# A decoder layer on eight cores: fetches in quarters and halves, a reordered ramp, and a second normalisation over three tiles and one

## The chip, the cores and the metric

The program runs on the 8 cores of one Trainium2 chip. The metric is the time of one execution, in microseconds on the device, of the slowest core. Each core has five engines that run their own instruction streams and meet at semaphores: TensorE (PE, matmuls and transposes), VectorE (DVE), ScalarE (ACT), GpSimd (POOL), and SyncE (SP), which here issues every large DMA.

## The reference

One decoder layer over a batch of 4 items with 512 tokens of 512 features each, in three residual steps:

```
x = x + attn(layernorm(x))     # Mamba-2: in_proj (512 -> 2368), causal conv of 4 taps, silu,
                               #   scan over 64 heads of 16 and a state of 128, gate, rms norm, out_proj
x = x + xattn(layernorm(x))    # two smooth-quant linears; batch item b is "expert" b:
    s  = sqrt(max(amax_x, EPS) / max(amax_w, EPS))     # amax over tokens / over rows, per input feature
    xs, ws = x / s, w * s                              # scales per row, round to -127..127, matmul
    h = smooth_quant_linear(x, gate_up_w);  a = silu(gate) * up;  out = smooth_quant_linear(a, down_w)
x = x + ffn(x)  # 8 experts of 1024, softmax router, top-p weights (0.9), all experts computed
```

The per-feature maximum `amax_x` of the second step runs over all 512 tokens of an item, so nothing of the quantisation can start before all four tiles of 128 tokens are normalised.

## The kernel before

Two cores share a batch item. Each does all 512 tokens of it in the first two steps, and its own 256 tokens in the experts. Four tiles of 128 tokens (`TT` = 4). The program is written by hand as one instruction stream an engine with explicit semaphores; no planner orders anything, and the order in the code is the order on the engine.

**Start (0 to 43.7 us on the slowest core).** SP fetches x (L405), then in_proj's weights by five groups of columns (L408, the first of 320 columns, the others of 512, 1 MB each, in f32 into `room`), and out_proj's weights by tiles of 128 rows (`wout_in`, L413, 256 KB each, two buffers). The decays of the scan come out of running sums per token: they are written to DRAM (`cums_out`, L416) and read back spread over the partitions (`cums_in`, L423: four transfers of 32 partitions, the *quarters*, two buffers for four groups). The per-head end decays go the same way (`spread`, L447, read back by `decays_in`, L427, as `et`).

**The turn loop (43.7 to 170 us).** `TURN` counts i from -1 to 8. Units of four heads flow through it: POOL takes differences of the sums (L578), ACT a Relu and an Exp of them (L727, L728), DVE masks them (L937), SP copies the masked blocks onto the diagonal blocks of a zeroed tile by eight DMAs of 64 KB a turn (L484, the *placements*; each unit after the third waits for the PE that read its buffer), and PE multiplies with them (L1466, `ind`). Beside that run in_proj's later groups (the bf16 split of their weights on ACT L632 and DVE L864, `win_split`), the convolution (ACT L675 first tap `conv_in`, DVE L890 the other taps, ACT L684 silu `conv_out`), the gate (ACT L721), the carried state (POOL L557, DVE L954 and L957, PE L1438), the sums over parts (DVE L1012 to L1024) and the split of out_proj's weights (ACT L743, DVE L1035). In turn 3 SP fetches x again for the residual (`xc`, L468, 1 MB), and in turn 6 the first expert weights (L438). These fetches stand ahead of their turn's placements on SP.

**Second normalisation and the two linears (170 to 231 us).** DVE takes the row maxima of the weights (`weight_rows(lin)`, L1045), splits expert weights (`first_low`, L944), adds the residual per tile (L1058, out_proj's PSUM bank by the inverse root `rs`), takes mean and variance (L1069, L1073), the inverse root (`root_of`, `refined`: ACT takes Ln and Exp at L652 and L653, DVE a Newton step at L846 to L849), normalises (L1078), and, after PE has transposed a tile (L1480), takes the per-feature maxima (`largest_z`, L1064). The maximum over the tiles (L1114) starts the quantisation.

**Experts (231 us to the end).** PE-bound, streamed weights.

## Time and profile before

| | us |
|---|---|
| median of 3 runs (lowest, highest) | 488.84 (488.31, 490.39) |
| the profiled execution, its own time | 489.11 |
| span of its slowest core, from first to last instruction | 487.6 |
| spans of the eight cores | 481.4 to 487.6 |
| PE busy in that span | 436.1 (89%) |
| DVE, ACT, POOL busy | 339.2, 242.6, 89.1 |

All rows are of the slowest core, core 7, unless a line says otherwise, and times count from the first instruction of that core. The profiled execution lies 0.27 us above the median. A row's idle time in brackets is that of the engine ahead of the instruction, with what released it; "x4" counts instructions.

### The profile page before, as it was taken

How to read it: one execution, taken by the hardware profiler on the slowest of the kernel's cores; microseconds unless marked ns; L12 is line 12 of the kernel's file. 1: busy time of each engine (PE TensorE's matmuls, PEld its weight loads, DVE VectorE, ACT ScalarE, POOL GpSimd, SP SyncE). 2: the span in 40 equal slices, each digit the busy share in tenths (PEclk: the TensorE clock that was granted, in tenths of full speed). 3: DMA queues.
4: the chain of work that ended last, by engine and by line, in shares of the span. 5: the costliest groups of instructions: out<-in, count | busy, mean ns of one | idle time of the engine just before them, and what ended most of it. 6: DMA issues, size and time to landing. Idle time of an engine off the chain costs nothing.

```text
span 487.6 us, 9465 instructions; the slowest of 8 cores (481.4 to 487.6 us)
## 1 busy us (share of the span) xinstructions
PE 436.1 (89%) x3298; PEld 303.6 (62%) x3298; DVE 339.2 (70%) x512; ACT 242.6 (50%) x325; POOL 89.1 (18%) x100
## 2 busy tenths in 40 slices
PE   0798999999999935757999999999999999999997
PEld 0565665566664524333885885867858778587683
DVE  3677989989877879786386686573875838838131
ACT  1569556565543425652475554463553636636020
POOL 5456444545421003012600000000000000000000
PEclk9998899999999966757999999999999999999999
DMA  5976757453477922010698478475584765843001
GB/s 122 295 206 156 128 146 170 104 173 94 103 150 231 307 96 87 1 44 1 194 284 252 136 202 278 138 218 201 177 271 135 231 226 139 272 115 125 2 1 43
DMA packets 59775, 76.23 MB, mean 156 GB/s; under 512 B 6544, under 2 KB 43920, under 8 KB 59344
## 3 DMA queue, kind: packets, MB, share of 16 engines
q1 hardware_dynamic: 58576, 75.51, 53.8%
q8 instruction: 27, 0.44, 0.4%
q10 hardware_dynamic: 1152, 0.12, 0.2%
q14 instruction: 20, 0.16, 0.1%
HBM read 70.50 MB, written 0.92 MB: 146 GB/s over the span
## 4 chain that ended last, share of the span: by engine, by line
PE 63%; DVE 12%; issue 7%; ACT 6%; DMA 6%; SPq 2%; POOL 2%; DVEq 1%; POOLq 0%; ACTq 0%
PE ps L1310 18%; PE ps L1312 18%; PE ps L1311 18%; PE ps L1466 3%; DMA spread_c<-in_upT 2%; SPq L484 2%; DMA room<-decays 1%; DMA spread_c<-cums 1%; PE ps L1553 1%; DMA cums<-worka 1%; DVE win L944 1%; DVE wsc L1140 1%; PE ps L1453 1%; PE ps L1450 1%; PE ps L1535 1%
## 5 line engine op out<-in xcount | busy, mean ns | idle before, releaser
L1310 PE MATMUL ps<-bT,win 128*128 128x256 bf16 x256 | 70.1, 274 | 0.1
L1312 PE MATMUL ps<-bT,win 128*128 128x256 bf16 x256 | 70.1, 274 | 0.0
L1311 PE MATMUL ps<-cT,win 128*128 128x256 bf16 x256 | 70.1, 274 | 0.0
L1310 PE MATMUL ps<-bT,worka 128*128 128x256 bf16 x256 | 69.8, 273 | 0.0
L1311 PE MATMUL ps<-cT,worka 128*128 128x256 bf16 x256 | 69.8, 273 | 0.0
L1312 PE MATMUL ps<-bT,workb 128*128 128x256 bf16 x256 | 69.8, 273 | 0.0
L1290 DVE TENSOR_TENSOR gs<-cacc,ps 128x512 f32<-128x512 f32 x32 | 21.8, 681 | 56.6 <-ACT cacc L825 56.4
L825 ACT ACTIVATE cacc<-ps 128x512 f32<-128x512 f32 x32 | 18.8, 588 | 64.0 <-PE ps L1312 64.0
L817 ACT ACTIVATE xn<-gs 128x512 bf16<-128x512 f32 x32 | 20.1, 629 | 59.0 <-DVE gs L1290 56.7
L1293 DVE TENSOR_TENSOR spread_c<-gs,xn 128x512 bf16<-128x512 f32 x32 | 22.7, 708 | 27.0 <-ACT xn L817 27.0
L1273 DVE TENSOR_TENSOR workb<-room,worka 128x1024 bf16<-128x1024 f32 x32 | 37.4, 1221 | 2.8 <-ACT worka L647 2.8
L1466 PE MATMUL ps<-room,worka 128*32 128x128 f32 x512 | 31.3, 412 | 1.1 <-DMA room<-decays 1.1
L647 ACT ACTIVATE worka<-room 128x1024 bf16<-128x1024 f32 x32 | 31.4, 1040 | 0.0
L1273 DVE TENSOR_TENSOR win<-room,win 128x1024 bf16<-128x1024 f32 x24 | 28.1, 1220 | 2.3 <-ACT win L647 2.3
L647 ACT ACTIVATE win<-room 128x1024 bf16<-128x1024 f32 x28 | 27.6, 1041 | 2.3 <-DMA room<-in_gateT 2.3
L1310 PE MATMUL ps<-xn,win 128*128 128x512 bf16 x72 | 28.4, 394 | 0.4 <-ACT gs L721 0.4
L1311 PE MATMUL ps<-xn,win 128*128 128x512 bf16 x72 | 28.1, 390 | 0.0
L1312 PE MATMUL ps<-xn,win 128*128 128x512 bf16 x72 | 28.1, 390 | 0.0
L1310 PEld LDWEIGHTS ps<-bT,win 128*128 128x128 bf16 x256 | 25.2, 99 | 4.3 <-issue 1.0
L1311 PEld LDWEIGHTS ps<-cT,win 128*128 128x128 bf16 x256 | 25.2, 98 | 3.3
L1310 PEld LDWEIGHTS ps<-bT,worka 128*128 128x128 bf16 x256 | 25.1, 98 | 3.3
L1311 PEld LDWEIGHTS ps<-cT,worka 128*128 128x128 bf16 x256 | 25.0, 98 | 3.3
(274 smaller groups left out, 974.3 us busy)
## 6 DMA issues: line engine op xcount, KB each, us to landing
room<-in_downT SPq DMA_DIRECT2D x32, 512.0 KB, 5.1
room<-in_gateT SPq DMA_DIRECT2D x30, 512.0 KB, 4.7
room<-in_upT SPq DMA_DIRECT2D x30, 512.0 KB, 5.3
room<-in_winT SPq DMA_DIRECT2D x4, 1024.0 KB, 14.6
spread_c<-cums SPq DMA_DIRECT2D x16, 256.0 KB, 5.4
room<-decays SPq DMA_DIRECT2D x64, 64.0 KB, 2.7
et<-spread SPq DMA_DIRECT2D x8, 448.0 KB
wst<-in_woutT SPq DMA_DIRECT2D x8, 256.0 KB, 7.3
```

What stands on the lines that cost most here:

```text
L484: sp.dma_start(placed_m[u % 3][r, :, r].rearrange("p x t h -> p x (t h)"), v[r]).then_inc(placed[u % 3], 16)
L647: nc.scalar.activation(place(guh, dnh, e, n), stage(m), ACT.Copy).then_inc(w_high, 1)
L817: nc.scalar.activation(hhi[:, e % 2, 2 * c:2 * c + 2].rearrange("p c t -> p (c t)"), hf[:, u % 2], ACT.Copy).then_inc(h_high, 1)
L825: nc.scalar.activation(sgl[:, u % 2], ps[:, u % 2], ACT.Silu).then_inc(silu_done, 1)
L944: nc.vector.tensor_tensor(place(gul, dnl, 0, m), stage(m), place(guh, dnh, 0, m), ALU.subtract).then_inc(w_low_first, 1)
L1273: nc.vector.tensor_tensor(place(gul, dnl, e, n), stage(m), place(guh, dnh, e, n), ALU.subtract).then_inc(w_low, 1)
L1290: nc.vector.tensor_tensor(hf[:, u % 2], sgl[:, u % 2], ps[:, 2 + u % 2], ALU.mult).then_inc(h_done, 1)
L1293: nc.vector.tensor_tensor(hlo[:, e % 2, v].rearrange("p c t -> p (c t)"), hf[:, u % 2], hhi[:, e % 2, v].rearrange("p c t -> p (c t)"), AL ...
L1310: nc.tensor.matmul(dst, wh, mh, start=first, stop=False)
L1311: nc.tensor.matmul(dst, wh, ml, start=False, stop=False)
L1312: return nc.tensor.matmul(dst, wl, mh, start=False, stop=last)
L1466: ins = nc.tensor.matmul(ps[r, 7, tt * P:(tt + 1) * P], head, placed_m[u % 3][:, x_, :, 2 * p + a], start=(a == 0), stop=(a == 1))
```

## The change

It does five things and leaves PE's matmuls and the experts alone.

- **Start, SP.** The fifth weight group and the second out_proj tile are fetched after the first sums have been written and read back, and after the spread's store, instead of before them.
- **Turns, SP.** `cums_in(2)` is split in two halves, issued behind the placements of turns -1 and 0. `cums_in(3)` is split into one quarter behind the placements of turn 1, one behind those of turn 2, and two behind those of turn 3. The residual fetch is two halves of 512 KB, behind the placements of turns 4 and 5.
- **Ramp, ACT, POOL, DVE.** On ACT the split of weight group 3 and the first out_proj scaling stand in turn -1 behind the first Exp, the first tap of tile 4 (`conv_in(4)`) ahead of the first gate and of the second unit's Relu and Exp. POOL does the first end-state decay (`decay(0, 2)`) ahead of the second difference; DVE does `win_split(3)` right ahead of `win_split(4)`.
- **Second normalisation.** Tiles 0 to 2 take residual, statistics and root together, then tile 3. ACT normalises instead of DVE (Identity with scale `rn` and bias `nb` = -mean x rn, a new small DVE operation `offsets`). All four `largest_z` come at the end.
- **Moved under waits.** `first_low(2)` and `first_low(3)` move behind the two roots' small inputs; `weight_rows(1)` moves from this path to the first linear, ahead of its first result.

```diff
+            def channels_in(g):
+                c0, n = GROUPS[g]
                 sp.dma_start(raw_win[g], winT[:, c0:c0 + n].rearrange("(k p) n -> p k n", p=P)).then_inc(ld_win[g], 16)
+            for g in range(4):
+                channels_in(g)
...
-            wout_in(1)
...
             sp.dma_start(spread, heads_e).then_inc(sp_w, 16)
+            channels_in(4)
+            wout_in(1)
             cums_in(1)
...
-                if i == 0:
-                    sp.wait_ge(subd, 2)
-                    cums_in(2)
-                if i == 1:
-                    sp.wait_ge(subd, 4)
-                    cums_in(3)
-                if i == 3:
-                    sp.wait_ge(subd, 6)
-                    sp.dma_start(xc, x).then_inc(ld_res, 16)
...
+                if i in (-1, 0):
+                    sp.wait_ge(subd, 2)
+                    cums_in(2, (2 * i + 2, 2 * i + 3))
+                if i in (1, 2):
+                    sp.wait_ge(subd, 4)
+                    cums_in(3, (i - 1,))
+                if i == 3:
+                    cums_in(3, (2, 3))
+                if i in (4, 5):
+                    sp.wait_ge(subd, 6)
+                    h = slice(2 * i - 8, 2 * i - 6)
+                    sp.dma_start(xc[:, h], x[:, h]).then_inc(ld_res, 16)
...
+                if n == 0:
+                    decay(n, 2)
                 if c < NX:
                     pool.wait_ge(cin, c + 3)
                     difference(c)
-                if 0 <= n < NX:
+                if 1 <= n < NX:
                     decay(n, 2)
...
                 if i == -1:
+                    wout_scaled(n)
+                    win_split(3)
                     win_split(4)
+                    conv_in(c + 3)
                 elif c < NX:
-                    conv_in(c + 2)
+                    if i:
+                        conv_in(c + 2)
                     conv_out(c + 2)
...
-            root(slice(0, TH), 3)
+            root(slice(0, 3), 3)
+            def normalized(tt):
+                nc.scalar.activation(zn[:, tt, :], xc[:, tt, :], ACT.Identity, bias=nb[:, tt:tt + 1],
+                                     scale=rn[:, tt:tt + 1]).then_inc(zr, 1)
+            act.wait_ge(nbr, 1)
+            for tt in range(3):
+                normalized(tt)
+            root(slice(3, TT), 4)
             weight_high(5)
-            root(slice(TH, TT), 4)
+            act.wait_ge(nbr, 2)
+            normalized(3)
...
             weight_rows(0)
-            first_low(2)
             dve.wait_ge(ssq, 1)
             root_of(ps[:, 7, 0:TT], slice(0, TT), 1.0 / DIN)
-            first_low(3)
+            first_low(2)
             refined(rs, slice(0, TT), 2)
...
             residual(0)
-            link(residual(1))
+            residual(1)
+            link(residual(2))
             spread_of(0)
-            link(spread_of(1))
-            root_of_pair(0)
...
+            spread_of(1)
+            link(spread_of(2))
+            root_over(range(3))
+            first_low(3)
+            refined(rn, slice(0, 3), 3)
+            own.wait(own.n)
+            offsets(slice(0, 3))
+            link(residual(3))
             link(spread_of(3))
...
+            for tt in range(TT):
+                largest_z(tt)
...
+                    weight_rows(1)
                     dve.wait_ge(wsb, 1)
                     gated_linear(0)
```

SP's stream at the start, before the change, from the last weight groups to the first `et`; `room` is the weights' staging, `wst` out_proj's, `cums` the sums in DRAM, `spread_c` the buffer that they are read back into:

```order
L408 DMA room<-in_winT 128x4x512 x4
L413 DMA wst<-in_woutT 128x512 x2
L416 DMA cums<-worka 128x4x16
L423 DMA spread_c<-cums 32x4x512 x4
L416 DMA cums<-worka 128x4x16
L447 DMA spread<-workb 64x1024
L423 DMA spread_c<-cums 32x4x512 x4
L416 DMA cums<-worka 128x4x16 x2
L427 DMA et<-spread 128x1x896
```

The same place with the change, whose line numbers are its own (L411 for L408, L419 for L413, L422 for L416, L429 for L423, L452 for L447, L433 for L427):

```order
L411 DMA room<-in_winT 128x4x512 x3
L419 DMA wst<-in_woutT 128x512
L422 DMA cums<-worka 128x4x16
L429 DMA spread_c<-cums 32x4x512 x4
L422 DMA cums<-worka 128x4x16
L452 DMA spread<-workb 64x1024
L411 DMA room<-in_winT 128x4x512
L419 DMA wst<-in_woutT 128x512
L429 DMA spread_c<-cums 32x4x512 x4
L422 DMA cums<-worka 128x4x16 x2
L433 DMA et<-spread 128x1x896
```

One group of 1 MB and one tile of 256 KB moved from ahead of the first write of the sums to behind the spread's store, and so ahead of the second group's reading back.

SP's stream in turns 5 and 6 before the change, from turn 5's placements (L484) to turn 6's; the first two expert weights (L438) are issued in turn 6:

```order
L484 DMA room<-decays 32x2x256 x8
L427 DMA et<-spread 128x1x896
L438 DMA spread_c<-in_gateT 128x4x256
L438 DMA spread_c<-in_upT 128x4x256
L484 DMA room<-decays 32x2x256 x8
```

The same place with the change (L482 for L484, L433 for L427, L444 for L438; L496 is the residual's fetch):

```order
L482 DMA room<-decays 32x2x256 x8
L496 DMA spread_c<-in_x 128x1024
L433 DMA et<-spread 128x1x896
L444 DMA spread_c<-in_gateT 128x4x256
L444 DMA spread_c<-in_upT 128x4x256
L482 DMA room<-decays 32x2x256 x8
```

The second half of the residual now stands between turn 5's placements and what turn 6 fetches; before, all of it was issued in turn 3.

DVE's stream in the second normalisation before the change, from the last residual to the maximum over the tiles; `mv` are mean and variance, `axt` the per-tile maxima, `awr` the row maxima of the weights:

```order
L1058 SCALAR_TENSOR_TENSOR spread_c<-ps,rs,spread_c 128x512
L1069 BN_STATS st<-spread_c 128x6 x2
L1073 BN_AGGR mv<-st 128x2 x2
L841 TENSOR_SCALAR ve<-mv 128x2
L1064 TENSOR_REDUCE axt<-ps 128x4 x2
...
L1078 TENSOR_SCALAR spread_c<-spread_c,mv,rn 128x512 x2
L1045 TENSOR_REDUCE awr<-xs 128x2
L1046 TENSOR_SCALAR awr<-awr 128x2
L1047 RECIPROCAL awr<-awr 128x2
L1064 TENSOR_REDUCE axt<-ps 128x4 x2
L1114 TENSOR_REDUCE axm<-axt 128x4
```

The same place with the change, from the fourth tile's residual on (L1085 for L1058, L1096 for L1069, L1100 for L1073, L1091 for L1064, L1139 for L1114; L1107 is `offsets`):

```order
L1085 SCALAR_TENSOR_TENSOR spread_c<-ps,rs,spread_c 128x512
L1096 BN_STATS st<-spread_c 128x6
L1100 BN_AGGR mv<-st 128x2
L870 TENSOR_SCALAR ve<-mv 128x1
...
L878 TENSOR_TENSOR rn<-r 128x1
L1107 SCALAR_TENSOR_TENSOR nb<-mv,rn 128x1
L1091 TENSOR_REDUCE axt<-ps 128x4 x4
L1139 TENSOR_REDUCE axm<-axt 128x4
```

The normalising operations and the second linear's row maxima left DVE's path, and the four maxima of the tiles came together at its end. ACT's stream holds the normalising operations instead (L778), three and then one behind the fourth tile's root (L665, L666); L660 is the split of expert weights:

```order
L665 ACTIVATE r<-ve 128x3
L666 ACTIVATE r<-r 128x3
L778 ACTIVATE spread_c<-spread_c,nb,rn 128x512 x3
L665 ACTIVATE r<-ve 128x1
L666 ACTIVATE r<-r 128x1
L660 ACTIVATE win<-room 128x1024
L778 ACTIVATE spread_c<-spread_c,nb,rn 128x512
L660 ACTIVATE win<-room 128x1024 x2
```

## Rows read from the trace of the kernel before

**Rows 1.** The cores: span and mean granted clock of TensorE.

```profile
core 0: 481.4 us, clock 0.961
core 7: 487.6 us, clock 0.951
```

**Rows 2.** By stage: length, PE, PEld, DVE, ACT, POOL (counts), clock, DMA share, GB/s.

```profile
43.70:170.00 126.30, 122.28 (x1026) 75.67 (x1026) 108.28 (x170) 71.25 (x88) 49.80 (x44) 0.97 0.64 159
170.00:231.00 61.00, 35.04 (x157) 21.07 (x156) 48.51 (x113) 25.74 (x49) 8.52 (x4) 0.68 0.15 50
```

**Rows 3.** Chain of waits, 24 to 80 us: start, duration, what.

```profile
25.25 5.61 DMA cums<-worka
...
62.16 7.05 DMA room<-decays
...
69.35 3.92 PE ps L1466 x58
```

**Rows 4.** Busy time in short stretches, columns as in rows 2.

```profile
24.00:28.00 4.00, 3.97 (x19) 2.43 (x20) 3.78 (x4) 1.07 (x3) 1.80 (x2) 1.00 1.01 357
...
134.00:137.00 3.00, 3.00 (x24) 2.50 (x22) 2.11 (x5) 2.96 (x4) 1.59 (x2) 1.00 0.19 47
...
44.00:52.00 8.00, 8.00 (x31) 4.97 (x31) 5.30 (x9) 7.88 (x8) 4.59 (x4) 0.57 0.57 135
```

**Rows 5.** Timeline of DVE, 51 to 60 us: start, duration, line, operation.

```profile
51.22 0.69 DVE L988 TENSOR_TENSOR et<-et,ps 128x512 f32<-128x512 f32 x1 [0.96 <-DMA et<-spread]
...
59.47 1.49 DVE L937 TENSOR_TENSOR decays<-decays,workb 128x512 f32<-128x512 f32 x2
```

**Rows 6.** Timeline of ACT, 41 to 54 us.

```profile
41.50 1.06 ACT L727 ACTIVATE decays<-decays 128x1024 f32<-128x1024 f32 x1 [1.05 <-POOL decays L578]
42.64 1.28 ACT L728 ACT_TABLE_LOAD   x1
...
52.59 0.76 ACT L675 ACTIVATE cacc<-ps,cb,cw 128x512 f32<-128x512 f32 x1
```

**Rows 7.** Waits, 40 to 170 us: who waits for whom, us in total, times, longest.

```profile
PE ps L1438 <- DVE workb L954: 1.5, 2, 0.8
...
PE ps L1466 <- DMA room<-decays: 1.1, 2, 0.7
```

**Rows 8.** DVE's third addition of parts by its line: durations least, median, longest.

```profile
L1020 DVE TENSOR_TENSOR workb<-workb,et x8: 424/425/2461, 70.6 to 155.7; 128x256 f32<-128x256 f32 x8
```

**Rows 9.** Timeline of POOL at 70 us.

```profile
70.30 2.44 POOL L578 TENSOR_TENSOR decays<-spread_c,worka 128x1024 f32<-128x1024 f32 x1 [3.49 <-DMA room<-decays]
```

**Rows 10.** Chain of waits, 134 to 160 us.

```profile
136.50 10.90 DMA spread_c<-in_upT
```

**Rows 11.** Timeline of DVE from 158 us and at 199.66 us.

```profile
158.45 2.28 DVE L1045 TENSOR_REDUCE awr<-xn 128x4 f32<-128x2048 f32 x1
...
162.43 1.21 DVE L944 TENSOR_TENSOR win<-spread_c,win 128x1024 bf16<-128x1024 f32 x1
...
175.65 1.00 DVE L1078 TENSOR_SCALAR spread_c<-spread_c,mv,rn 128x512 f32<-128x512 f32 x2
176.57 1.21 DVE L1045 TENSOR_REDUCE awr<-xs 128x2 f32<-128x1024 f32 x1
...
179.65 0.18 DVE L1114 TENSOR_REDUCE axm<-axt 128x4 f32<-128x16 f32 x1
...
199.66 0.75 DVE L1196 SCALAR_TENSOR_TENSOR workb<-ps,xsc,worka 128x512 f32<-128x512 f32 x1 [1.28 <-PE ps L1553]
```

**Rows 12.** DVE's operations of the second normalisation in groups: count, busy us, mean ns.

```profile
L1058 DVE SCALAR_TENSOR_TENSOR spread_c<-ps,rs,spread_c 128x512 f32<-128x512 f32 x4 | 2.9, 747 | 0.2 <-DVE rs L849 0.2
L1064 DVE TENSOR_REDUCE axt<-ps 128x4 f32<-128x512 f32 x4 | 2.6, 686 | 0.0
L1069 DVE BATCH_NORM_STATS2 st<-spread_c 128x6 f32<-128x512 f32 x4 | 2.6, 684 | 0.1
```

**Rows 13.** Timeline of PE, 174 to 182 us.

```profile
176.34 1.94 PE L1480 MATMUL ps<-ident,spread_c 128*128 128x128 f32 x8 [4.60 <-DVE spread_c L1078]
```

More of the change, by code:

```diff
@@ L416, in cums_out, with cums_in @@
                 sp.dma_start(cums[g].rearrange("t p h -> p t h"), c32[:, g]).then_inc(cs_w[g], 16)
-            def cums_in(g):
+            def cums_in(g, quarters=range(NB)):
                 sp.wait_ge(cs_w[g], 16)
-                for j in range(NB):
+                for j in quarters:
                     r = slice(j * BL, (j + 1) * BL)
@@ L721, in gate_silu, with wout_scaled @@
                 nc.scalar.activation(gs[:, q % 3], ps[:, 1, :], ACT.Silu).then_inc(gsd, 1)
+            def wout_scaled(n):
+                act.wait_ge(ld_wout[n % 2], 16 * (n // 2 + 1))
+                nc.scalar.activation(wout_h[:, n, :], wst[:, n % 2], ACT.Identity,
+                                     scale=nw[:, n:n + 1]).then_inc(wout_high, 1)
             for i in TURN:
@@ L740, in _ @@
                     nc.scalar.activation(sqb, hg[y % 2], ACT.Square).then_inc(sqd, 1)
-                if 0 <= n < NX:
-                    act.wait_ge(ld_wout[n % 2], 16 * (n // 2 + 1))
-                    nc.scalar.activation(wout_h[:, n, :], wst[:, n % 2], ACT.Identity,
-                                         scale=nw[:, n:n + 1]).then_inc(wout_high, 1)
+                if 1 <= n < NX:
+                    wout_scaled(n)
                 if 0 <= n < NX - 1:
@@ L1065, in largest_z, with root_over @@
                                         AX.X, ALU.max, apply_absolute_value=True).then_inc(t2r, 1)
-            dve.wait_ge(ld_res, 16)
+            dve.wait_ge(ld_res, 32)
             def spread_of(tt):
                 return nc.vector.bn_stats(st6[:, tt, :], xc[:, tt, :])
-            def root_of_pair(tt):
-                for t in (tt, tt + 1):
+            def root_over(tiles):
+                for t in tiles:
                     ins = nc.vector.bn_aggr(mv[:, t, :], st6[:, t, :])
                 link(ins)
-                root_of(mv[:, tt:tt + 2, 1], slice(tt, tt + 2))
@@ L1077, in normalized, with offsets @@
-            def normalized(tt):
-                nc.vector.tensor_scalar(zn[:, tt, :], xc[:, tt, :], mv[:, tt, 0:1], rn[:, tt:tt + 1],
-                                        ALU.subtract, ALU.mult).then_inc(zr, 1)
+                t = slice(tiles[0], tiles[-1] + 1)
+                root_of(mv[:, t, 1], t)
+            def offsets(t):
+                nc.vector.scalar_tensor_tensor(out=nb[:, t], in0=mv[:, t, 0], scalar=-1.0, in1=rn[:, t],
+                                               op0=ALU.mult, op1=ALU.mult).then_inc(nbr, 1)
@@ L1081, in _ @@
             residual(0)
-            link(residual(1))
+            residual(1)
+            link(residual(2))
             spread_of(0)
-            link(spread_of(1))
-            root_of_pair(0)
-            third = own.mark(residual(2))
-            refined(rn, slice(0, TH), 3)
-            normalized(0)
-            normalized(1)
-            fourth = own.mark(residual(3))
-            own.wait(third)
-            spread_of(2)
-            own.wait(fourth)
-            link(spread_of(3))
-            root_of_pair(2)
@@ L1096, in _ @@
-            largest_z(0)
-            largest_z(1)
-            refined(rn, slice(TH, TT), 4)
-            normalized(2)
-            normalized(3)
-            weight_rows(1)
-            largest_z(2)
-            largest_z(3)
+            spread_of(1)
[6 more added lines that the diff above has]
+            link(residual(3))
+            link(spread_of(3))
@@ L1105, in _ @@
+            root_over(range(3, TT))
+            refined(rn, slice(3, TT), 4)
+            own.wait(own.n)
+            offsets(slice(3, TT))
+            for tt in range(TT):
+                largest_z(tt)
             for lin in range(2):
```

7 lines of the change are left out of this document (3 added, 4 removed).

## The prediction

> **What bounds the kernel now.** I read the cores first. They lie 6.2 us apart, and the slowest, core 7, also shows a lower mean clock, 0.951 against 0.961 on core 0 [rows 1]; so part of what the metric counts is a clock that the slow cores lose somewhere. Then the busy time by stage. In the turn loop PE works 122.28 of 126.30 us [rows 2]: four microseconds are all that any other engine or DMA can give back there, except for what PE does at a low clock. In the second normalisation and the linears PE works 35.04 of 61.00 us and DVE 48.51 [rows 2], so there DVE's order and its waits set the end. The experts are bound by PE, and the change leaves them alone: what is won ahead of them should reach the end in full.
>
> The chain of waits then shows three places where a transfer, not PE, is last in the loop. The first sums' write to DRAM takes 5.61 us although it is tiny [rows 3], while the queues move 357 GB/s at a DMA share of 1.01 [rows 4]: it stands behind the weights. The second unit's placements take 7.05 us to land and release `ind` at 69.35 [rows 3]. The first expert weights take 10.90 us at 136.50 [rows 10]. PE's own waits in the loop are small: 1.1 us for placements in two waits, and 1.5 us for DVE in two waits of about 0.8 each, ahead of the state's product L1438 [rows 7]. DVE's cause for the latter is seen in one addition that takes 2.461 us instead of 0.424 [rows 8], at 70.6, while POOL's difference runs from 70.30 for 2.44 us [rows 9]: the two engines' work on the same memory did not overlap.
>
> **The change, part by part.** All terms are in the clock of the profiled execution on core 7 (489.11 us, span 487.6); it lies 0.27 us above the median of 488.84, and I subtract the sum from that median.
>
> *Start.* 1.25 MB (1.31 million bytes) leave the queue ahead of the sums. At 357 GB/s [rows 4] that is 3.7 us, so the sums come back some 3 us earlier. Not all of it counts. ACT waited only 1.05 us for POOL's difference before the Relu at 41.50 [rows 6]; for the rest it was busy, so the first Exp comes 1.05 us earlier and no more. On the way to the second unit, mask L937 at 59.47 is fed by DVE's own work, which had waited 0.96 us for `et` [rows 5], and the win is again about one microsecond. I take -1.05 us. The bounds are 0 (DVE and PE had no room: PE is busy for all 8.00 us from 44 to 52 [rows 4]) and -3.0 (all of the earlier landing). ACT's new order covers itself: from proj(4), first needed by the tap at 52.59 [rows 6], to the end of the second Exp lie the tap 0.76, two table loads of 1.28, a gate of about 0.6 and two passes of 1.06 [rows 6], together 6.0 us; counted from about 52.0 the Exp is done at 58.0, ahead of the mask at 59.47 [rows 5]. This costs nothing while that 1.4 us of cover stands; if group 4 of the weights made the tap later than 53.4, every further microsecond would be PE's.
>
> *Turns, what leaves.* The placements of turn 0 and 1 no longer stand behind 1 MB (1.05 million bytes) of sums read back, which at 357 GB/s is 2.9 us of the 7.05. `ind(1)` gains here with the start's term, not again. But the difference at 70.30, idle for 3.49 us behind those placements [rows 9], moves about 3 us earlier, away from the addition that it held up by 2.04 us [rows 8]; the same should hold one turn later, since PE's two waits of about 0.8 are a turn apart. Of 1.5 us [rows 7] I take two thirds: -1.0 us, bounds 0 (the difference meets another addition) and -1.5.
>
> *Turns, what comes late.* The last two quarters of the third group of sums are now fetched at the end of turn 3, 524 KB, 1.5 us at 357 GB/s. The difference that reads them slips by some 2 us and can meet DVE's additions as that of 70.30 did. One such meeting cost about 0.75 us of PE (half of 1.5 [rows 7]); I take half of this, +0.4, bounds 0 and +0.9.
>
> *The late half.* The second half of the residual, again 524 KB, is issued between turn 5's placements and turn 6's `et`, weights and placements. What is queued behind it on SP ends in the chain of 10.90 us [rows 10], and PE has no slack there: it already waits for placements [rows 7]. At 357 GB/s it costs 1.5 us. The stretch just before, 134 to 137, has a DMA share of only 0.19 [rows 4], so some of it is absorbed: I take +1.0. The lower bound is +0.5 (two thirds fall into that stretch). The upper is the slow row, 135 GB/s between 44 and 52 us [rows 4]: 3.9 us. I stay near the fast row since the half is a plain transfer of 128 partitions, like the weights. The first half, a turn earlier, has no such queue behind it and I cost it at nothing; without that cover it would cost as much again.
>
> *Second normalisation.* Before, DVE goes from 158.45 to the maximum over the tiles at 179.65 almost without a pause [rows 11]. Leaving it: four normalising operations, two of them 1.00 [rows 11], so 2.0; and `weight_rows(1)`, from 176.57 to the last two maxima: 179.65 - 176.57 = 3.08, less two maxima of 0.69 [rows 12], 1.7. That is 3.7. Entering: two `offsets`, each about a small operation of 0.18 [rows 11] and a gap, 0.55 together. Then ACT is waited for: it normalises three tiles before it takes the fourth's root. The nearest row for such an operation, 512 wide with two operands per partition, is the first tap, 0.76 [rows 6]; three are 2.3 us, and DVE meanwhile has a residual of 0.75, a statistic of 0.68 [rows 12] and about 0.5 of small work, 1.9 in all. It waits 0.4 for these and about 0.5 for the root, 0.9. The first root is covered by `first_low(3)`, 1.21 [rows 11]. At the end ACT's fourth operation (0.76) and four of PE's transposes (half of 1.94 [rows 13], 0.97) take 1.7; DVE has three maxima, 2.06, meanwhile, so they are covered; I charge 0.2 for the hand-overs. `weight_rows(1)` now lies where DVE idles 1.28 us before 199.66 [rows 11], needs 1.7, and I charge 0.1 since PE's next results are awaited as well. Sum: -3.7 + 0.55 + 0.9 + 0.2 + 0.1 = -1.95, say -1.9. Bounds: -2.4 if ACT needs only DVE's 0.5 an operation, -1.2 if it needs the 1.06 of the wide Relu [rows 6].
>
> *Sum:* -1.05 - 1.0 + 0.4 + 1.0 - 1.9 = **-2.55 us**, 486.3 us (486.6 in a run like the profiled one).
>
> **The rivals.**
>
> *The clock comes back as well: 483.3 us.* On core 7 the granted clock is 0.57 between 44 and 52 us [rows 4], with PE busy throughout, although core 0's mean is 0.961 [rows 1]. If PE is fed without the pause before it, the lower level may not be granted. Half of those 8 us at 1.2 instead of 2.4 GHz would be some 3 us of PE, of which little more than 1.3 can show before the next wait; and the stage from 170 us has a mean of 0.68 [rows 2]. 1.3 there and 1.7 in the later stage make 483.3. For it: fast cores exist in the same run. Against: nothing in the change feeds PE at 44 directly.
>
> *Start and turns do nothing: 488.3 us.* The ramp may be bound by PE and DVE, which are busy there, so that earlier sums only wait elsewhere. Then the normalisation's -1.9 is left, against +1.4 of late transfers: -0.5.
>
> *The late transfers cost more than all else wins: 489.7 us, slower.* The half at 135 GB/s costs 3.9 and the quarters 0.9: -1.05 - 1.0 + 0.9 + 3.9 - 1.9 = +0.85. Where the start and the turns give nothing either, it is 491.7. It decides from the point where the half costs 3.55. For it: the chain of 10.90 us, in which transfers crowd already; against: the stretch of 0.19 just before. The Trainium skill speaks for this rival: its page "SBUF — State Buffer", section "The DMA setup-cost knee", puts a fixed 2 us on a transfer beside its bytes at 436 GB/s, so that a half would cost 3.2 us and not 1.0, an estimate by which the sum would be -0.35 us, 488.5 us. The row of 357 GB/s neither shows nor excludes that, since many transfers were in flight in it.
>
> **How the numbers follow.** The forecast has 0.45 (its own range 485 to 487.8), the clock 0.19, the rival without gain at the start 0.18, and the late transfers 0.18. A difference of 0.5%, 2.44 us, is about what a measurement of this kernel can tell from no change. Faster than 486.4: all of the clock's 0.19 and 0.27 of the forecast, 0.46. Slower than 491.3: 0.11 of the late transfers' 0.18. The rest, 0.43, is the same. The range from 483.2 to 490.0 leaves out the lower side of the clock's case, about 0.08, and the late transfers' cases beyond 490, 0.12.
>
> **What would show it.** Right: the first sums' write below 3 us and the first Relu near 40.4; `ind(1)` near 68.3; no addition of 2.4 us at the third and fourth turn; the maximum over the tiles 1.9 us closer to its start at `weight_rows(0)`, with ACT's normalising operations near 0.76. Wrong: `ind(1)` still at 69.3 with a wait for DVE ahead of it; the expert weights of turn 6 landing over 13 us after their issue and PE waiting over 2 us for turn 7's placements; DVE waiting over 1.5 us for ACT's second root.

## The result and the profile after

The changed kernel is **slower**: 492.64 us (median of 11 runs, 490.22 to 515.67) beside 489.63 us for the kernel before (11 runs); the ratio is 1.0073, 95% interval 1.0049 to 1.0098, so +0.73% or about 3.6 us. Runs in which one die's clock stayed low, the ones above 500 us among them, are left out of every ratio and every mean of spans here and below. The forecast was 486.3 us with a range up to 490.0.

The slowest core of the profiled execution (491.58 us) is now core 1. Core 7 of before [rows 1] is 0.9 us shorter than it was:

```profile
core 1: 490.0 us, clock 0.948
...
core 7: 486.7 us, clock 0.951
```

Which core is slowest changes from run to run, so one core against itself says little. Two better measures are used below. One is the mean over the eight cores of a stretch in the profiled execution, read from the timelines of all cores. The other is the mean of the eight spans over all the runs that are left: 487.2 us for the change, with a standard error of 0.24, and 484.5 to 485.0 for the kernel before in the five later sets of runs.

Means over the eight cores of one profiled execution each, in us. "First difference" is POOL's; "unit" counts PE's block products (`ind`) from one to eight; "normalisation" runs from the first row maxima to the first maximum over the tiles, "first linear" from there to the second such maximum:

| kernel | first difference | start of unit 2 | units 2 to 5 | 5 to 6 | 7 to 8 | normalisation | first linear | DVE waits for the first et |
|---|---|---|---|---|---|---|---|---|
| before | 38.34 | 68.61 | 41.85 | 13.45 | 9.90 | 21.30 | 26.71 | 0.42 |
| changed | 35.43 | 68.49 | 40.75 | 15.47 | 11.79 | 19.55 | 27.49 | 1.60 |

The table holds most of the story in small: the sums come 2.9 us earlier and unit 2 does not; units 2 to 5 gain 1.1 us; then the step from unit 5 to 6 loses 2.0 and that from 7 to 8 loses 1.9; the normalisation gains 1.75 and the linear gives 0.8 back. These add to 1.7 of the 2.4 us by which the mean spans of the two executions differ; the rest lies in small pieces between unit 8 and the normalisation (0.3) and behind the first linear (0.4).

*The start.* The chain of waits of core 7, 24 to 72 us (start, duration, what), beside [rows 3]:

```profile
24.10 1.92 DMA cums<-worka
...
38.06 12.61 DMA et<-spread
...
50.77 0.70 DVE et L1017
...
68.91 3.12 PE ps L1492 x49
```

The first sums' write went from 5.61 to 1.92 us. But a new transfer is last now: `et`, issued behind the moved 1.25 MB and the second sums. DVE starts on it at 50.77, where it had started at 51.22 [rows 5]. Unit 2's block products begin at 68.84 on this core, 0.5 us earlier than before (0.1 in the mean).

*The late quarters.* Timeline of POOL on core 7, from 104 us; the difference is that of unit 7's decays, two units ahead of PE:

```profile
111.22 2.39 POOL L589 TENSOR_TENSOR decays<-spread_c,worka 128x1024 f32<-128x1024 f32 x1 [4.17 <-DMA spread_c<-cums]
```

DVE in the same stretch: the product with the gate (L1052) that follows the additions of the parts, the mask behind it, and the same product a turn later:

```profile
111.41 2.75 DVE L1052 TENSOR_TENSOR workb<-workb,gs 128x512 f32<-128x512 f32 x1 [0.17 <-DVE workb L1048]
...
114.28 1.49 DVE L966 TENSOR_TENSOR decays<-decays,workb 128x512 f32<-128x512 f32 x2
...
125.88 0.69 DVE L1052 TENSOR_TENSOR workb<-workb,gs 128x512 f32<-128x512 f32 x1 [0.17 <-DVE workb L1048]
```

And PE's waits behind that:

```profile
119.57 0.91 PE L1455 MATMUL ps<-xs,btok 128*128 128x128 f32 x6 [0.74 <-DVE xs L1009]
121.28 0.91 PE L1464 MATMUL ps<-cT,workb 128*128 128x128 f32 x6 [0.81 <-DVE workb L983]
```

POOL waits 4.17 us for the last half of the sums (4.0 to 6.5 on the eight cores), so its difference starts at 111.22 and meets DVE's product with the gate, which takes 2.75 us instead of the 0.69 of the next turn. The 2 us run through DVE's queue to PE, which waits 0.74 and 0.81; together that is the 1.5 us by which the step from unit 5 to 6 grew on this core.

*The late half.* The chain of waits of core 1, 104 to 156 us:

```profile
107.88 6.50 DMA spread_c<-cums
...
136.49 14.32 DMA spread_c<-in_upT
```

PE's waits on that core, 134 to 158 us:

```profile
148.68 0.91 PE L1464 MATMUL ps<-cT,workb 128*128 128x128 f32 x6 [0.82 <-DVE workb L1024]
152.48 3.91 PE L1492 MATMUL ps<-room,worka 128*32 128x128 f32 x64 [1.60 <-DMA room<-decays]
```

The expert weights of turn 6 land 14.32 us after their issue, 11.19 on the same core before; in the mean over the eight cores it is 13.1 after 9.6. PE waits 0.82 us for DVE, which had itself waited 2.4 for the last `et`, and 1.60 for the last placements, where this core had waited for neither. Over the eight cores PE's mean wait in this step is 1.4 us for placements (2.2 the longest) and 0.4 for DVE.

*The second normalisation.* DVE on core 7, beside [rows 11]:

```profile
158.87 2.28 DVE L1073 TENSOR_REDUCE awr<-xn 128x4 f32<-128x2048 f32 x1
...
174.52 0.16 DVE L875 TENSOR_TENSOR r<-r 128x1 f32<-128x1 f32 x1 [0.77 <-ACT r L666]
...
178.05 0.69 DVE L1091 TENSOR_REDUCE axt<-ps 128x4 f32<-128x512 f32 x1 [0.41 <-PE ps L1506]
178.85 0.18 DVE L1139 TENSOR_REDUCE axm<-axt 128x4 f32<-128x16 f32 x1
...
197.58 1.21 DVE L1073 TENSOR_REDUCE awr<-xs 128x2 f32<-128x1024 f32 x1
...
199.35 0.75 DVE L1221 SCALAR_TENSOR_TENSOR workb<-ps,xsc,worka 128x512 f32<-128x512 f32 x1
```

ACT's normalising operations on the same core:

```profile
171.80 2.22 ACT L778 ACTIVATE spread_c<-spread_c,nb,rn 128x512 f32<-128x512 f32 x3 [1.88 <-DVE nb L1107]
...
175.90 0.81 ACT L778 ACTIVATE spread_c<-spread_c,nb,rn 128x512 f32<-128x512 f32 x1 [0.54 <-DVE nb L1107]
```

From 158.87 to 178.85 it takes 19.98 us, 1.2 less than the 21.20 of [rows 11]. DVE waits 0.77 for ACT's second root and 0.41 for PE, the three normalising operations take 2.22 us. `weight_rows(1)`, 197.58 to 199.35, now runs right into the first gated result, ahead of which DVE no longer idles at all. That result begins 20.5 us after the maximum over the tiles on all eight cores; before, it began after 19.7 to 20.0.

### The profile page after: what moved, and what is told of

It reads as the page before. It is cut to its first block, busy times and chain, and to the rows that moved or that the text cites. A ratio compares the mean times of both kernels' runs of the same rounds, so it can differ in the third digit from the quotient of the medians.

```text
span 490.0 us, 9477 instructions; the slowest of 8 cores (481.7 to 490.0 us)
## 1 busy us (share of the span) xinstructions
PE 435.6 (89%) x3298; PEld 302.8 (62%) x3298; DVE 338.5 (69%) x510; ACT 245.9 (50%) x329; POOL 89.9 (18%) x100
## 4 chain that ended last, share of the span: by engine, by line
PE 60%; DVE 14%; DMA 10%; issue 7%; ACT 4%; SPq 4%; DVEq 1%; POOL 0%; ACTq 0%; POOLq 0%
PE ps L1336 18%; PE ps L1338 18%; PE ps L1337 18%; DMA spread_c<-in_upT 3%; DMA et<-spread 3%; SPq L482 2%; DMA cums<-worka 2%; PE ps L1492 2%; PE ps L1579 1%; DMA spread_c<-cums 1%; DMA spread_c<-in_x 1%; DVE win L973 1%; DVE cacc L919 1%; SPq L429 1%; DVE wsc L1165 1%
## 5 line engine op out<-in xcount | busy, mean ns | idle before, releaser
L1319 DVE TENSOR_TENSOR spread_c<-gs,xn 128x512 bf16<-128x512 f32 x32 | 22.6, 706 | 26.8 <-ACT xn L846 26.8
L660 ACT ACTIVATE worka<-room 128x1024 bf16<-128x1024 f32 x32 | 31.4, 1040 | 0.0
L660 ACT ACTIVATE win<-room 128x1024 bf16<-128x1024 f32 x28 | 27.7, 1042 | 3.4 <-DMA room<-in_gateT 3.4
```

The source lines that it names most:

```text
L660: nc.scalar.activation(place(guh, dnh, e, n), stage(m), ACT.Copy).then_inc(w_high, 1)
L1319: nc.vector.tensor_tensor(hlo[:, e % 2, v].rearrange("p c t -> p (c t)"), hf[:, u % 2], hhi[:, e % 2, v].rearrange("p c t -> p (c t)"), AL ...
```

## The experiments

The theory after the result: the two late fetches stand on the path and cost more than all else wins. The rival: a loss of clock or of bandwidth as a whole, of which the steps are only the place. Ratios are to the kernel before, timed on the same chip.

**One repair at a time, on the changed kernel.** First the sums, fetched earlier:

```diff
                 if i in (1, 2):
                     sp.wait_ge(subd, 4)
-                    cums_in(3, (i - 1,))
-                if i == 3:
-                    cums_in(3, (2, 3))
+                    cums_in(3, (2 * i - 2, 2 * i - 1))
```

> The changed kernel with one edit: the third group of sums is fetched in two halves at the ends of turns 1 and 2, not a quarter, a quarter and a half at the ends of turns 1, 2 and 3. Theory (the late transfers stand on the path of turns 4 to 7): POOL's difference of unit 6 no longer waits for the sums (it waited 4.2 us on core 7 and 5.9 on core 5) and runs near 107.5 us instead of 111.2 to 114.9, no long addition follows it, the step of PE's block products from unit 5 to unit 6 falls from 15 to 17 us to the 13.5 of the other turns, and the time falls by 1.5 to 2.5 us from the changed kernel's, to about 490 to 491. Rival (the loss lies in the clock and in DMA bandwidth as a whole): the step stays at 15 or the time stays within 0.7 us of the changed kernel's.

Measured: 1.0077 (1.0050 to 1.0104). The step from unit 5 to 6 is back at 13.45 on all eight cores, POOL no longer waits for the sums, as its timeline on core 7 shows:

```profile
107.05 2.37 POOL L587 TENSOR_TENSOR decays<-spread_c,worka 128x1024 f32<-128x1024 f32 x1 [0.66 <-ACT cacc L686]
```

But the step from 7 to 8 grew from 11.79 to 12.75 and the time did not move. The theory's mechanism held and its price did not. Of the 2.0 us won at unit 6, 1.0 was lost again at unit 8; I read this as waited out there, because the transfers of turns 5 and 6 do not come earlier by it. The rest was lost ahead of unit 5 (unit 2 at 69.48, steps from 2 to 5 of 41.48), where single executions differ by as much. DVE on core 0 of this run waits for the last `et`:

```profile
145.34 0.69 DVE L1015 TENSOR_TENSOR et<-et,ps 128x512 f32<-128x512 f32 x1 [3.55 <-DMA et<-spread]
```

Next, the residual:

```diff
-                if i in (4, 5):
+                if i == 4:
                     sp.wait_ge(subd, 6)
-                    h = slice(2 * i - 8, 2 * i - 6)
-                    sp.dma_start(xc[:, h], x[:, h]).then_inc(ld_res, 16)
+                    for h in (slice(0, 2), slice(2, TT)):
+                        sp.dma_start(xc[:, h], x[:, h]).then_inc(ld_res, 16)
```

> The changed kernel with one edit: both halves of the residual are issued at the end of turn 4, none at the end of turn 5. Theory: the first expert weights issued in turn 6 land in about 11 us instead of 12.3 (core 7) and 14.3 (core 1), PE's last block products start 1.4 to 3 us earlier after those of the turn before (step from 12 to 13 us back to 10 or 10.6), and the time falls by 1.5 to 2.5 us, to about 490 to 491. Rival: 1 MB at the end of turn 4 only moves the queue, turn 5's placements become late, and the time stays within 0.7 us of the changed kernel's.

Measured: 1.0027 (1.0005 to 1.0048), 2.2 us below the change. The step from 7 to 8 is 9.97, that from 5 to 6 still 15.43. The wait for the last `et` is gone on seven of the eight cores; on core 7 it had been 1.57:

```profile
144.82 0.68 DVE L1017 TENSOR_TENSOR et<-et,ps 128x512 f32<-128x512 f32 x1
```

Then the second linear's row maxima, moved from the linear into DVE's wait for ACT's second root:

```diff
             root_over(range(3, TT))
+            weight_rows(1)
             refined(rn, slice(3, TT), 4)
...
-                    weight_rows(1)
                     dve.wait_ge(wsb, 1)
```

> The changed kernel with one edit: the row maxima of the second linear's weights (1.7 us of DVE) stand in DVE's wait for ACT's root of the fourth tile, not ahead of the first linear's first result. Theory (the move charged the linear 1.1 us on cores at the full clock): from the first maximum over the tiles to the second falls by about 1.1 us, the second normalisation grows by about 0.9 (1.7 less the wait of 0.77), and the time stays within 0.5 us of the changed kernel's. Rival (hidden in the linear, as I charged it): the time grows by 0.9 us.

Measured: 1.0090 (1.0075 to 1.0105). The linear falls from 27.49 to 26.81, the normalisation grows from 19.55 to 20.25: 0.7 moved from one place to the other. In the time this is +0.17%, 0.8 us, with intervals that overlap: it cannot be told from the theory's 0.5 nor from the rival's 0.9. The mean span, 487.4 for 487.2, speaks for the theory.

And the three together:

> The three edits together on the changed kernel. Theory: the gains of the quarters and the half add, 3 to 5 us below the changed kernel, so 487.5 to 489.5, at or slightly below the kernel before. Rival (one shared bandwidth loss that only moves): less than 2 us below the changed kernel.

Measured: 0.9991 (0.9978 to 1.0005), 4.0 us below the change; mean span 0.86 us below before. The late half hides the quarters' cost as long as it is there; without it, the quarters are worth 1.8 us more (with the rows, which are worth nothing). The rival of a loss as a whole is out as a cause of its own: two fetches, moved by a turn, give everything back.

**The start and the ramp.** On the three repairs together, `et` was moved ahead of the second out_proj tile and the second sums:

```diff
             channels_in(4)
+            sp.wait_ge(sp_w, 16)
+            decays_in(0)
             wout_in(1)
             cums_in(1)
             cums_out(2)
             cums_out(3)
-            sp.wait_ge(sp_w, 16)
-            decays_in(0)
```

> The three edits together, and the first unit's end decays (et) read back right behind the fifth weight group, ahead of the second out_proj tile and the second group of sums. Theory (the start's gain stops at et, which lands at 49 to 54 us whatever comes earlier): DVE no longer waits for et (before this edit 0.3 to 3.8 us on the eight cores), et's first use moves from 52 (mean) to 49 or earlier, PE's second block products from 69.4 (mean) to 67.5 or earlier, and the time falls by 1.5 to 2.5 us, to about 486 to 487. Rival (the ramp is bound by DVE's or PE's own work): DVE's wait goes but the second block products stay above 68.7 and the time within 0.7 us of the three edits' 488.3.

Measured: 0.9993 (0.9972 to 1.0014). DVE's wait for `et` went from 2.33 to 0.00 us (mean), unit 2 from 69.44 to 68.40; the time did not follow. So `et` was a wait, but not one whose end carries through: half of my theory fell. Two runs on the ramp, the first with start and ramp as before, the second with the ramp alone as before and `et` first:

> The three edits together, with the start's order of fetches and the ramp's order on ACT, POOL and DVE as before. Theory (start and ramp give nothing, since et ends the ramp): the second block products start at 68.6 (mean) as before, the time is 0 to 1.5 us below the three edits' 488.3, so 486.8 to 488.3. Rival (the start's earlier sums are worth the 1 us that I forecast): the time is 1 us or more above the three edits'.

Measured: 0.9989 (0.9971 to 1.0007), unit 2 at 69.32.

> The three edits with the ramp's order as before, the start's fetches as changed and et ahead of the second out_proj tile and the second sums. Theory (et is the ramp's last wait, and the engines' order matters little): within 0.7 us of the kernel that differs from it only in the ramp's order. Rival (the reordered ramp is what loses): 1 us or more below it; or (it is what wins) 1 us or more above it.

Measured: 0.9994 (0.9977 to 1.0011), unit 2 at 69.88, mean span 0.4 us below before where its neighbour with the changed ramp had 0.8. No order of the ramp can be told from another by these times.

**One part alone, on the kernel before.** Each is the change's own edit and nothing else; the turns are in their early form (sums in halves behind the placements of turns -1 to 2, both halves of the residual behind those of turn 4).

> The kernel before with the start's order of fetches alone changed (fifth weight group and second out_proj tile behind the spread's store). Theory (et ends the ramp, and its place behind all these bytes is the same): POOL's first difference comes 2 to 3 us earlier, DVE waits for et on most cores, PE's second block products do not come earlier, and the time is within 0.5 us of the kernel before or up to 1 us above it. Rival (my forecast): 1 us below it.

Measured: 0.9979 (0.9962 to 0.9996), so -1.0 us; mean span -0.2 with a standard error of 0.24. Unit 2 is at 68.52 as before, and the steps from 2 to 5 (41.38) lie where other kernels with this stretch unchanged have them. Two further pairs tell more of the start: the kernel with the three repairs is no faster than its neighbour with start and ramp as before (0.9991 and 0.9989), and the pair at the end of this section that differs in the start alone lies 0.2 us apart. The -1.0 is not seen again.

> The kernel before with the ramp's order on ACT, POOL and DVE alone as changed, the fetches as before. Theory (the ramp's order changes no last wait; et and the placements end it): the second block products at 68.6 (mean) within 0.7, the time within 0.4 us of the kernel before. Rival (the first Exp no longer stands behind the weights' split, so the second unit comes earlier by about 1 us): 0.7 us or more below; or (the tap of tile 4 holds ACT up until PE's results) 0.7 us or more above.

Measured: 0.9994 (0.9977 to 1.0011), unit 2 at 68.89.

> The kernel before with the turns' fetches alone changed, in their early form: the sums' second and third groups in halves behind the placements of turns -1 and 0, 1 and 2, both halves of the residual behind those of turn 4. Theory (sums behind the placements free POOL's differences from the long additions, and nothing comes late): the steps between PE's block products are 13.5 us from unit 2 on where they were 14 to 15.3, 1 to 1.5 us less in all, 487.8 to 488.3 beside 489.3 before. Rival (the ramp and the clock set these steps): within 0.4 us of the kernel before.

Measured: 1.0003 (0.9980 to 1.0025). The steps from unit 2 to 5 take 40.53, six of eight cores at three times the 13.45 of an undisturbed turn; unit 2 itself came at 69.85. In the time there is no gain, the rival's case.

> The kernel before with the third group of sums as changed, quarter, quarter and half behind the placements of turns 1, 2 and 3, and nothing else. Theory: PE's step from unit 5's block products to unit 6's goes from 13.5 to 15 us or more, and with no late half behind it the time rises by 1 to 2.5 us, since the gain of the freed placements in turn 1 is smaller. Rival (hidden, as the earlier quarters run without the late half hid it): within 0.5 us.

Measured: 1.0036 (1.0008 to 1.0064), +1.8 us; step 5 to 6 15.20. Its waits on core 5, 104 to 128 us (who for whom, us in total, times, longest):

```profile
POOL decays L581 <- DMA spread_c<-cums: 6.3, 1, 6.3
...
DVE workb L960 <- POOL workb L560: 2.7, 1, 2.7
```

Here the late difference holds up POOL's own small product behind it, and DVE waits 2.7 us for that: the second way in which it costs.

> The kernel before with the residual as changed, a half behind the placements of turn 4 and a half behind those of turn 5, and nothing else. Theory: PE's last step of block products grows from 9.8 to 10.6 us to 11.2 or more and the time rises by 1.5 to 2.5 us. Rival (it costs 1.0 or less, as I forecast, and turn 3 gives some of it back): within 0.7 us.

Measured: 1.0063 (1.0040 to 1.0086), +3.1 us; step 7 to 8 12.25 against 9.90; no other step grew (unit 2 came at 69.76, but the steps from 2 to 5 took 40.88, so that unit 5 was as late as before). Waits on its slowest core, core 4, 134 to 160 us:

```profile
ACT win L649 <- DMA spread_c<-in_gateT: 8.5, 1, 8.5
DVE et L990 <- DMA et<-spread: 4.4, 1, 4.4
...
PE ps L1440 <- DVE workb L997: 2.8, 1, 2.8
```

Here the transfer that hurts is the last `et`, directly behind the half: DVE waits 4.4 us, and PE 2.8 for DVE. In the mean over the cores PE waits 1.4 us for DVE and 0.5 for placements in this step, the other way round than in the change (0.4 and 1.4). So which of the transfers behind the half holds PE up differs; no run moved `et` or the placements by themselves.

The normalisation, first with the row maxima in the root's wait, then exactly as changed, then with the row maxima cut in two:

> The kernel before with the second normalisation alone as changed, the second linear's row maxima in the wait for the fourth tile's root. Theory: from the first row maxima to the first maximum over the tiles 20.0 to 20.6 us instead of 21.2, and from there to the second 26.8 instead of 26.75 (means), so 0.6 to 1.2 us below the kernel before. Rival (the stage's clock gives it back): no difference beyond 0.3 us.

Measured: 1.0013 (0.9995 to 1.0032), mean span +0.3; normalisation 20.59, linear 27.11. The expected gain is not there.

> The kernel before with the second normalisation alone exactly as changed, the second linear's row maxima ahead of the first linear's first result. My forecast's term: 1.9 us below the kernel before. Theory now (the path gains 1.7 from first row maxima to the first maximum over the tiles, and the linear loses 0.7 of it, since PE's results are there before DVE has done the row maxima): 19.5 us for the first stretch instead of 21.2, 27.5 for the second instead of 26.75 (means over the cores), and 0.5 to 1.0 us in the time. Rival (the path is not DVE's: PE's or the expert weights' time sets what follows): no difference.

Measured: 0.9996 (0.9980 to 1.0012), -0.2 us; mean span -0.5; normalisation 19.72, linear 27.23.

```diff
             root_over(range(3, TT))
+            rows_max(0)
             refined(rn, slice(3, TT), 4)
...
                 nc.vector.reciprocal(sr[:, 0:n], sm[:, 0:n]).then_inc(sbr, 1)
+                if not lin:
+                    own_rows = own.mark(rows_max(1))
...
                 nc.vector.reciprocal(rw_[:], wsc[:]).then_inc(wsi, 1)
+                if not lin:
+                    own.wait(own_rows)
+                    link(nc.vector.tensor_scalar(awr[:, KD:], awr[:, KD:], QEPS, None, ALU.max))
+                    nc.vector.reciprocal(awr[:, KD:], awr[:, KD:]).then_inc(awr_done, 1)
...
-                    weight_rows(1)
```

> The kernel before with the second normalisation as changed, but the second linear's row maxima cut in two of 0.68 us, one in DVE's wait for ACT's root of the fourth tile (0.77) and one in its wait for PE's spread of the scales (0.74), the two small operations behind the weights' scales. Theory (DVE's path pays for every us that is not under a wait): 19.5 us in the first stretch and 26.9 in the second, so 1.3 to 1.7 us below the kernel before, 487.3 to 487.8. Rival (what is gained ahead of the first linear is not handed on): within 0.4 us of the kernel before.

Measured: 1.0000 (0.9986 to 1.0015), mean span -0.4; normalisation 19.75, linear 27.36: the two small operations (about 0.45 with their gaps) lie open in the linear, and the 1.3 to 1.7 us that I expected are not there.

**What gains, put together.** Without the changed start and ramp:

> Start and ramp as before, the turns' fetches in their early form, the second normalisation as changed with the row maxima cut in two under waits. Theory (the parts that gain, without those that stand on the path): 1.5 to 2.5 us below the kernel before, 486.7 to 487.7. Rival (they share one wait and do not add): within 1.2 us below.

Measured: 0.9985 (0.9966 to 1.0003), 0.7 us below before and not 1.5 to 2.5; mean span -1.3. And with them, the ramp as changed and as before:

> The changed kernel with the three places repaired: sums in halves at the ends of turns 1 and 2, both halves of the residual at the end of turn 4, the second linear's row maxima cut in two under DVE's waits. Theory (the parts add to a microsecond or more once nothing is late): 1.5 to 2.5 us below the kernel before in the time, and 1.0 to 1.6 below in the mean span of the eight cores. Rival (the changed ramp takes back what the start gives): no better than the kernel with start and ramp as before, which was 0.7 us below.

Measured: 0.9977 (0.9962 to 0.9993), mean span -1.5.

> The same with the ramp's order on ACT, POOL and DVE as before. Theory: the ramp's order matters little, so within 0.7 us of the run beside it, and 1.5 to 2.5 us below the kernel before. Rival: the two differ by 1 us or more.

Measured: 0.9980 (0.9966 to 0.9995), mean span -1.4. The two agree within 0.2 us, so the ramp's order is worth nothing that shows. Both are faster than the kernel before by 1.0 to 1.1 us and about 4.6 below the change. In the time the start alone does as well (-1.0), in the mean span they are the best of this study. What is still crowded shows in the step from unit 6 to 7: 14.56 in the first of the two and 13.66 in the second, 13.53 before.

The turns and the normalisation gain more beside each other than alone: -1.3 in the mean span (0.23 standard error) where the turns alone had -0.2 and the normalisation in this form -0.4. The errors do not settle whether they need each other.

## Why the prediction was wrong, by its own steps

The terms of the sum, each beside the part run alone on the kernel before:

| step | forecast | alone, time (95%) | trace |
|---|---|---|---|
| start | -1.05 | -1.0 (-1.9 to -0.2) | unit 2 not earlier (68.52 and 68.61) |
| ramp | 0 | -0.3 (-1.1 to +0.5) | unit 2 at 68.89 |
| turns, what leaves | -1.0 | +0.1 (-1.0 to +1.2) | units 2 to 5: 40.53 for 41.85 |
| late quarters | +0.4 | +1.8 (+0.4 to +3.1) | units 5 to 6: 15.20 for 13.45 |
| late half | +1.0 | +3.1 (+2.0 to +4.2) | units 7 to 8: 12.25 for 9.90 |
| normalisation | -1.9 | -0.2 (-1.0 to +0.6) | 19.72 for 21.30, linear 27.23 for 26.71 |
| sum | -2.55 | +3.5 | |

The parts alone add to +3.5 us and the change measured +3.6. Two of them overlap (in the change, the quarters' cost is hidden by the half's), and the intervals of the parts put some 2.5 us of uncertainty on their sum, so the agreement is in part luck. Of the 6.1 us between the forecast and this sum the late half makes 2.1, the normalisation 1.7, the quarters 1.4 and the turns 1.1.

**The late half was mis-sized, the largest miss.** "At 357 GB/s it costs 1.5 us ... I take +1.0" measured 3.1. I priced the bytes and let part of them fall into a quiet stretch. What the runs show is that the half stands directly ahead of the last `et`, for which DVE then waits 4.4 us on the slowest core (4.8 the longest), and that PE waits for DVE there as well as for the placements. I had named `et`, the weights and the placements as what is queued behind, and of PE's waits only that for the placements; I gave none to `et`. That DVE had no slack for `et` either stood in the trace of before, core 7, 40 to 170 us; the longer of the two waits is that for the last `et`:

```profile
DVE et L988 <- DMA et<-spread: 2.4, 2, 1.4
```

The rival on the late transfers had the mechanism, with an upper bound of 3.9 and a deciding point of 3.55; the measured value lies between the forecast and that point, and the change is slower because what should have won did not arrive either. The estimate that went with it, 3.2 us for a half by the page "SBUF — State Buffer" of the Trainium skill (section "The DMA setup-cost knee"), agrees with the 3.1 measured, though the runs do not show that a fixed cost is its cause.

**The late quarters were mis-sized.** Forecast +0.4, bounds 0 and +0.9; alone they cost 1.8, beyond the bound, though the interval begins at 0.4. I took the price of one meeting between POOL's difference and a DVE addition from before. The step that failed is the 2 us by which I let the difference slip: it waited 4.2 us on core 7 and 5.2 in the mean for the sums, and it met DVE at another place, the product with the gate ahead of the mask, or held up POOL's product that DVE waits for. Either way PE's step grew by 1.4 us or more on every core.

**The normalisation gained on the trace most of what was forecast for its path, and gave part of it away behind.** Of the 3.7 us that left the path I counted 2.05 as won on it: it was 1.75 (mean; 1.2 on core 7). The price of an ACT operation (0.76 from the first tap, measured 2.22 for three and 0.81) was right and DVE's wait for the second root nearly so (0.9 forecast, 0.77 measured); the 0.41 for PE at the end I had taken as covered. The step that failed is "`weight_rows(1)` now lies where DVE idles 1.28 us": it needs 1.77 there, from 197.58 to 199.35, and I charged 0.1 for what is left over. The first gated result starts 0.5 to 0.8 us later for it. On core 7, where it is 0.5, it vanishes in the next wait, of 0.96 us, ahead of the second gated result; on core 0 the second result follows the first at once. Both in the profiled execution before, core 7 and then core 0:

```profile
201.37 0.75 DVE L1196 SCALAR_TENSOR_TENSOR workb<-ps,xsc,worka 128x512 f32<-128x512 f32 x1 [0.96 <-PE ps L1553]
```

```profile
195.19 1.62 DVE L1196 SCALAR_TENSOR_TENSOR workb<-ps,xsc,worka 128x512 f32<-128x512 f32 x2 [1.19 <-PE ps L1553]
```

The idle ahead of the first result was on every core (0.92 to 1.28); the second wait that I counted on was core 7's, with 0.1 to 0.7 on the others. The linear lost 0.8 in the change and 0.5 with the part alone, of which some is scatter: kernels that leave it as before have means from 26.57 to 27.11. Why the 1.1 that the trace still shows are only 0.2 (up to 1.0) in the time stays open.

**The turns' gain is in the trace and not in the time.** The steps from unit 2 to 5 fell as forecast, by 1.1 in the change and 1.3 alone. But the six kernels with the turns' fetches as before show 41.38 to 41.89 for them, mean 41.6 (a seventh, without the residual's fetch in turn 3, has 40.88); the profiled execution that I read had 41.85, near the top, and core 7 two long additions. The price came from one execution in which it was high, and not all of it left: at 68 to 72 us six cores had an addition or a product with the gate of over 2 us before and four have one in the change, a turn later five and one. Alone, unit 2 came later by as much as the steps gained (69.85); since it did so too in the run with the late half alone (69.76), which does not differ from before until turn 3, scatter alone can do that.

**The start's size agrees with the time, its place does not, and the agreement may be luck.** Sums 3 us earlier and a gain of 1.0 were forecast, and -1.0 was measured, but unit 2 does not come earlier by it, as it should have by [rows 6]. In the change the first Relu on core 7 starts at 39.16, 2.3 us earlier and not 1.05, and still it does not help. The wait for `et` that I saw at 0.96 [rows 5] grew to 1.95 on that core (0.42 to 1.60 in the mean), and removing it gave nothing. By what way a gain of the start would reach the end is not shown; the mean span has only 0.2 of it, and the other pairs with and without the start do not show it again.

The rival of a clock that comes back is not seen: the mean clock of the eight cores is 0.952 after and 0.955 before. Its sum was also off: half of 8 us at half the clock is 2 us of PE, not 3.

## What to carry to other kernels

Split a fetch only where both pieces land ahead of the turn that is already full: what a transfer costs here is set less by its bytes than by the transfers queued behind it that an engine waits for, so give each of those a wait of its own when you read the queue's order. Take the price of a collision or a wait from several cores and executions, not from the slowest core of one: the second wait that took up the moved row maxima was long only on core 7. And when one late wait is removed without effect, look for the next one on the same path: the earlier quarters were worth nothing until the half had been moved too, and nearly 2 us afterwards.

## What the runs showed of the hardware

In the kernels that leave the first linear as before, it takes 26.1 to 27.6 us on their cores for the same instructions, and the length goes with the granted clock. Two cores of the profiled execution before, 20 to 24 us after the maximum over the tiles (length, busy time of PE, PEld, DVE, ACT and POOL, clock, DMA share, GB/s), core 0, whose linear took 26.39 us, and core 7 with 27.57:

```profile
195.26:199.26 4.00, 3.04 (x16) 1.37 (x13) 3.78 (x8) 1.34 (x4) 0.00 (x0) 1.00 0.00 0
```

```profile
199.65:203.65 4.00, 3.89 (x14) 1.50 (x12) 2.85 (x6) 1.09 (x4) 0.00 (x0) 0.73 0.00 0
```

Core 0 had the full clock (2.4 GHz) through that stretch, core 7 the lower one (1.2 GHz) for part of it, and their linears differ by 1.2 us. Over the 96 cores of the twelve such kernels, the 30 with the full clock there took 26.1 to 26.8 us and the ten with less than 0.8 of it 27.3 to 27.6. A microsecond won or lost in such a stage is as large as what goes with the clock on its own.
